# A transformer block on eight cores: the later half's maxima are added on VectorE, the first loads are split over two queues, the orders of work are drawn anew and the last unit uses two PSUM banks

**Profile.** The page is one execution under the profiler, slowest core; times in us unless marked ns, Lnnn a source line. Parts: engine busy times, 40 slices in busy tenths (PEclk is TensorE's granted clock), DMA queues, the critical chain, the costliest instruction groups (busy, mean ns, idle before and its releaser), DMA issues. The chain is left out here.

```text
span 115.8 us, 2580 instructions; the slowest of 8 cores (114.7 to 115.8 us)
## 1 busy us (share of the span) xinstructions
PE 106.7 (92%) x879; PEld 85.1 (74%) x879; DVE 77.3 (67%) x197; ACT 81.3 (70%) x191; POOL 69.6 (60%) x121
## 2 busy tenths in 40 slices
PE   5959999999999999999979999999999969999960
PEld 2425667387786676587757969998989959999950
DVE  5475999987589999780762854869997963333322
ACT  3728877979934523587778947777779958888860
POOL 7719569499999999433314052556444566575770
PEclk9999999999999999999999999999999999999997
DMA  2999996133500000000000000000000000000001
GB/s 32 198 280 307 295 349 256 37 71 71 116 0 6 0 0 0 0 6 0 0 0 6 0 0 0 6 0 0 3 0 3 6 21 24 0 0 6 0 0 45
DMA packets 3608, 6.20 MB, mean 54 GB/s; under 512 B 363, under 2 KB 2956, under 8 KB 3212
## 3 DMA queue, kind: packets, MB, share of 16 engines
q1 hardware_dynamic: 3180, 5.65, 17.4%
q10 hardware_dynamic: 416, 0.39, 1.3%
HBM read 5.00 MB, written 0.26 MB: 45 GB/s over the span
## 5 line engine op out<-in xcount | busy, mean ns | idle before, releaser
L387 POOL TENSOR_TENSOR xt<-xt,probs 128x256 f32<-128x256 f32 x33 | 24.1, 730 | 20.4 <-ACT probs L537 16.2
L688 DVE TENSOR_REDUCE mx<-banks 128x2 f32<-128x768 f32 (+3 forms) x24 | 24.5, 1043 | 4.4 <-PE banks L907 4.1
L491 ACT ACTIVATE probs<-banks 128x768 f32<-128x768 f32 (+1 forms) x24 | 20.5, 891 | 8.8 <-PE banks L926 8.8
L1004 PE MATMUL banks<-wd_raw,probs 128*128 128x128 f32 x136 | 20.9, 277 | 1.7 <-DVE probs L758 1.7
L758 DVE TENSOR_TENSOR probs<-probs,banks 128x256 f32<-128x256 f32 x34 | 14.0, 419 | 12.6 <-PE banks L1004 11.4
L537 ACT ACTIVATE probs<-banks,comb 128x128 f32<-128x128 f32 x62 | 19.3, 367 | 2.2 <-PE banks L1004 0.7
L1004 PEld LDWEIGHTS banks<-wd_raw,probs 128*128 128x128 f32 x136 | 17.9, 190 | 2.1 <-ACT probs L537 1.3
L376 POOL TENSOR_SCALAR_AFFINE_SELECT probs<-probs 128x256 f32<-128x256 f32 x32 | 12.0, 407 | 11.1 <-ACT probs L491 10.8
L904 PE MATMUL banks<-k_stack,q_stack 128*128 128x512 f32 (+1 forms) x44 | 14.9, 420 | 0.0
L926 PE MATMUL banks<-qm_stack,k_stack 128*128 128x256 f32 (+1 forms) x96 | 14.8, 288 | 0.0
L926 PEld LDWEIGHTS banks<-qm_stack,k_stack 128*128 128x128 f32 x96 | 12.6, 190 | 1.1 <-ACT probs L491 0.4
(11 more groups left out here) (138 smaller groups left out, 216.6 us busy)
## 6 DMA issues: line engine op xcount, KB each, us to landing
wg_raw<-in_wg SPq DMA_DIRECT2D x1, 1088.0 KB, 10.4
wu_raw<-in_wu SPq DMA_DIRECT2D x1, 1088.0 KB, 13.5
wd_raw<-in_wd SPq DMA_DIRECT2D x1, 1088.0 KB, 15.6
k_stack<-rot SPq DMA_DIRECT2D x4, 128.0 KB, 2.7
proj_sb<-in_proj SPq DMA_DIRECT2D x1, 277.0 KB, 5.2
xt<-in_x SPq DMA_DIRECT2D x2, 128.0 KB, 5.2
trig_sb<-in_trig ACTq DMA_DIRECT2D x1, 256.0 KB, 6.1
trig_sb<-in_trig SPq DMA_DIRECT2D x1, 256.0 KB, 7.2
```

The costliest lines, as they stand in the source:

```text
L387: pool.tensor_tensor(y, y, ye[:, n % BUFFERS, :], ALU.add).then_inc(pool_sum, 1)
L491: act.activation(probs[h][:, g % 2, 2 * p:2 * p + 2, 512 * b:512 * b + width], two_banks("col", h, g, b, p)[:, :, 0:width], ACT.Exp, scale ...
L688: v.tensor_reduce(mx_of, src, AX.X, ALU.max).then_inc(dve_rows, 1)
L1004: last = mm(bank("down", n)[:, P * t:P * (t + 1)], hid[:, n % BUFFERS, P * t:P * (t + 1)], wd_gb[:, n % NF, :], start=True, stop=True)
```

**Timings so far.**

| | before |
|---|---|
| time, median of 3 runs | 117.51 us (117.31 to 118.0) |
| the profiled execution's own time | 117.73 us |
| its span on the slowest core (core 5) | 115.8 us (all cores 114.7 to 115.8) |
| granted TensorE clock of that core | 0.994 |
| busy: PE, DVE, ACT, POOL | 106.7, 77.3, 81.3, 69.6 us |
| POOL sums of the units, L387 | 33 instructions, 24.1 us, mean 730 ns |
| DVE row maxima, L688 | 24 instructions, 24.5 us, mean 1043 ns |
| identity product of the turn, L913 | 8 instructions, 2.8 us of PE, mean 350 ns |
| warm products, L825 | 31 instructions, the last at 23.0 us |
| busy PE of 15 us in 30:45, 45:60, 60:75, 75:90, 90:105 | 15.00, 14.37, 14.86, 14.40, 13.90 us |

**Reference program.**

```python
mod = (silu(c) @ wmod).reshape(8, 6, 1, 128)              # sa, ca, ga, sb, cb, gb
ga, gb = sign(ga) * max(|ga|, 0.25), sign(gb) * max(|gb|, 0.25)
h = layernorm(x) * (1 + ca) + sa                          # x: 8 x 512 x 128, one row of 8 per core
q = gelu(rope(h @ wqr + bqr)); k = gelu(rope(h @ wkr + bkr))   # 16 heads of 8
v = gelu(h @ wkv + bkv) @ wv + bv                         # latent of 32
x = x + ga * (softmax(causal(q k^T / sqrt(8))) v @ wo + bo)
h = layernorm(x) * (1 + cb) + sb
s = sigmoid(h @ gate_w.T); top 8 of 16 of (s + expert_bias); combine = 2.826 * s / sum(s of the 8)
x = x + gb * (sum over 16 experts of combine_e * down_e(silu(gate_e h) * up_e h) + shared expert)
```

**Modification.** The diff has four parts. In the later half (h = 1) the turn tile holds the transposed maxima alone: its first product is left out, and VectorE adds the tile to `q_stack` in the new step `with_maxima`, in place of ScalarE's copy; the first half is as before. The loads of `xt` (first half), `first_sb` and `proj_sb` are each cut in two, one part on SP's queue and one on ACT's, and the first half of `trig_sb` moves from ACT's queue to SP's. The last unit's two down products go to two banks and raise a semaphore of their own each, and DVE's two final steps wait for them singly. The durations, the earliest times and all weights of the scheduler are new, it gets a term `SETTLE` for a step that follows another of its own engine, and so the orders and banks of all engines are drawn anew. The other hunks raise wait counts from 16 to 32 for the loads in two parts, and give new durations to the steps.

```diff
+        def last_down(t):
+
+            return banks[:, bank_of["down", HALVES * NF - 1][t], 0:P]
...
-                return act_turns, quad(*at) + 1
+                return (act_turns, dve_turns)[at[0]], at[1] + 1
...
             rows = x.rearrange("(n p) e -> p n e", p=P)
-            sp.dma_start(xt[:, 0:HN, :], rows[:, 0:HN, :]).then_inc(x_loaded[0], 16)
-            sp.dma_start(proj_sb[:, :], proj_in).then_inc(proj_loaded, 16)
+
+            sp.dma_start(xt[:, 0:1, :], rows[:, 0:1, :]).then_inc(x_loaded[0], 16)
+            sp.dma_start(first_sb[0:P // 2, :], first_in[0:P // 2, :]).then_inc(first_loaded, 16)
+            sp.dma_start(proj_sb[0:P // 2, :], proj_in[0:P // 2, :]).then_inc(proj_loaded, 16)
+            sp.dma_start(trig_sb[:, :, half(0)], trig[:, :, half(0)]).then_inc(trig_loaded[0], 16)
             sp.dma_start(xt[:, HN:NT, :], rows[:, HN:NT, :]).then_inc(x_loaded[1], 16)
             sp.dma_start(trig_sb[:, :, half(1)], trig[:, :, half(1)]).then_inc(trig_loaded[1], 16)
             sp.dma_start(wmod_sb[:, :], wmod_in).then_inc(wmod_loaded, 16)
...
         @block.scalar
         def _(act):
-            act.dma_start(first_sb[:, :], first_in).then_inc(first_loaded, 16)
-            act.dma_start(trig_sb[:, :, half(0)], trig[:, :, half(0)]).then_inc(trig_loaded[0], 16)
+            act.dma_start(xt[:, 1:HN, :], x.rearrange("(n p) e -> p n e", p=P)[:, 1:HN, :]).then_inc(x_loaded[0], 16)
+            act.dma_start(first_sb[P // 2:P, :], first_in[P // 2:P, :]).then_inc(first_loaded, 16)
+            act.dma_start(proj_sb[P // 2:P, :], proj_in[P // 2:P, :]).then_inc(proj_loaded, 16)
             act.wait_ge(dve_warm, 1)
             act.wait_ge(pool_ident, 2)
             act.activation(idle[:, :], ident[:, 0:1], ACT.Silu)
             act.activation(identb[:, :], ident[:, :], ACT.Copy).then_inc(act_const, 1)
...
+            def with_maxima(h, g):
+                q = quad(h, g)
+                dve.wait_ge(pe_turns, q + 1)
+                h2, g2 = divmod(q - 2, QUADS)
+                dve.wait_ge(pe_cols, col_no[h2, g2, BLOCKS[h2] - 1, PAIRS - 1] + 1)
+                v.tensor_tensor(qm_stack[:, q % 2, :], q_stack[:, g, half(h)].bitcast(F32), bank("turn", h, g)[:, 0:HT], ALU.add).then_inc(dve_turns, 1)
...
             n = HALVES * NF - 1
             dve.wait_ge(pool_sum, n)
-            dve.wait_ge(pe_down, n + 1)
             for t in range(HN):
-                cols = slice(t * P, (t + 1) * P)
-                v.scalar_tensor_tensor(out=xn[:, HN + t, :], in0=bank("down", n)[:, cols], scalar=comb[:, HN + t, NE - 1:NE],
+                dve.wait_ge(pe_last, t + 1)
+                v.scalar_tensor_tensor(out=xn[:, HN + t, :], in0=last_down(t), scalar=comb[:, HN + t, NE - 1:NE],
                                        in1=y_sum[:, HN + t, :], op0=ALU.mult, op1=ALU.add).then_inc(dve_out, 1)
...
-                mm(dst[:, 0:HT], identr[:, :], q_stack[:, g, half(h)], start=True, stop=False, skip_group_check=True)
+                if h == 0:
+                    mm(dst[:, 0:HT], identr[:, :], q_stack[:, g, half(h)], start=True, stop=False, skip_group_check=True)
                 for t in range(HN):
                     last = mm(dst[:, t * P:(t + 1) * P], mcol[:, quad(h, g) % 2, t, :], identr[:, :],
-                              start=False, stop=True, skip_group_check=True)
+                              start=h == 1, stop=True, skip_group_check=True)
                 last.then_inc(pe_turns, 1)
 
             def col_pair(h, g, b, p):
-                wait(act_turns, quad(h, g) + 1)
+                wait((act_turns, dve_turns)[h], g + 1)
                 dst = two_banks("col", h, g, b, p)
                 for j in range(2):
...
                     wait(pool_wd, n // PIECE + 1)
                 for t in range(HN):
-                    last = mm(bank("down", n)[:, P * t:P * (t + 1)], hid[:, n % BUFFERS, P * t:P * (t + 1)], wd_gb[:, n % NF, :], start=True, stop=True)
-                last.then_inc(pe_down, 1)
+                    dst = last_down(t) if n == HALVES * NF - 1 else bank("down", n)[:, P * t:P * (t + 1)]
+                    last = mm(dst, hid[:, n % BUFFERS, P * t:P * (t + 1)], wd_gb[:, n % NF, :], start=True, stop=True)
+                    if n == HALVES * NF - 1:
+                        last.then_inc(pe_last, 1)
+                if n < HALVES * NF - 1:
+                    last.then_inc(pe_down, 1)
...
+SETTLE = dict(pe=0, act=90, dve=150, pool=60, sp=0)
...
 FAVOUR = {
-    ("attend", 0): 2000, ("attend", 1): 3000, ("ckv", 0): -41750, ("ckv", 1): 11750, ("col", 0): -40250, ("col", 1): 250,
-    ("epilogue", 0): -1500, ("keys", 1): 5000, ("mask", 0): -22500, ("mask", 1): 9000, ("queries", 0): 1750, ("route", 0): 13500,
-    ("row", 0): -3250, ("row", 1): 80250, ("setup", 0): 23000, ("split", 1): 16000, ("turn", 0): 64500, ("turn", 1): -20000,
-    ("values", 0): 5250, ("values", 1): -6500, ("weigh", 0): 8500, "exp_table": 17000, "gated_weights": 11000, "gates": -7000,
-    "high_weights": 6000, "kv": -63000, "low_weights": 14250, "mods": -8750, "silu_table": -4000, "spread": -13250, "weigh": 250,
-    "wo": 15750, "zeros": 16500,
+    ("attend", 0): 16250, ("ckv", 1): -19250, ("col", 0): 17250, ("col", 1): 0, ("epilogue", 0): 1750, ("epilogue", 1): 250,
+    ("keys", 1): 45000, ("mask", 0): 5000, ("mask", 1): 20750, ("queries", 0): 3500, ("queries", 1): 4000, ("route", 0): 23250,
+    ("row", 0): 7750, ("row", 1): 42250, ("setup", 0): 1000, ("setup", 1): -1500, ("split", 0): 16750, ("split", 1): -1250,
+    ("turn", 0): -6500, ("turn", 1): 20000, ("values", 0): -16000, ("values", 1): -3250, ("weigh", 1): -5250, "exp_table": -500,
+    "gated_weights": 500, "gates": -42250, "high_weights": 16000, "kv": -16000, "low_weights": -57250, "mods": -10000, "signs": 13250,
+    "silu_table": -33250, "spread": 12500, "wo": 22000, "zeros": -8000,
 }
...
-        hid.append(add("dve", 345, ("hidden", n), gate, downs[n - 3] if n >= 3 else None, empties=gate_up))
-        downs.append(add("pe", 430, ("down", n), hid[n], gated[e // PIECE], takes=1))
+            gate = add("dve", 340, ("gated", n), gate)
+        hid.append(add("dve", 340, ("hidden", n), gate, downs[n - 3] if n >= 3 else None, empties=gate_up))
+        downs.append(add("pe", 430, ("down", n), hid[n], gated[e // PIECE], takes=1 + (n == HALVES * NF - 1)))
         if n < HALVES * NF - 1:
-            weighed.append(add("act", 500 if e else 270, ("weigh", n), downs[n], routed[h] if e else None,
+            weighed.append(add("act", 540 if e else 270, ("weigh", n), downs[n], routed[h] if e else None,
                                summed[n - 3] if n >= 3 else None, empties=downs[n]))
-            summed.append(add("pool", 690, ("sum", n), weighed[n], normed[h]))
+            summed.append(add("pool", 730, ("sum", n), weighed[n], normed[h]))
+
+    ends = add("dve", 700, ("end",), downs[-1], summed[-1])
 
     way = dict.fromkeys(time, 0)
...
-            at = max([free[eng] + switch, soonest[key]] + [end[a] + LATENCY[eng] * (a[0] != eng) for a in needs[key]])
+            at = max([free[eng] + switch, soonest[key]] + [end[a] + (SETTLE[eng] if a[0] == eng else LATENCY[eng]) for a in needs[key]])
```

More of the change, by code:

```diff
@@ L169, in adaln_block @@
         act_whi, pool_wlo = sem("act_whi"), sem("pool_wlo")
-        pe_rows, dve_rows, pool_split, pe_turns, act_turns = sem("pe_rows"), sem("dve_rows"), sem("pool_split"), sem("pe_turns"), sem("act_turns")
+        pe_rows, dve_rows, pool_split, pe_turns, act_turns, dve_turns = sem("pe_rows"), sem("dve_rows"), sem("pool_split"), sem("pe_turns"), sem("act_turns"), sem("dve_turns")
         pe_cols, act_cols, pool_masked, pe_pv = sem("pe_cols"), sem("act_cols"), sem("pool_masked"), sem("pe_pv")
@@ L177, in adaln_block @@
         pe_gu, act_th, dve_p, dve_hid = sem("pe_gu"), sem("act_th"), sem("dve_p"), sem("dve_hid")
-        pe_down, act_ye, pool_sum, dve_out = sem("pe_down"), sem("act_ye"), sem("pool_sum"), sem("dve_out")
+        pe_down, pe_last, act_ye, pool_sum, dve_out = sem("pe_down"), sem("pe_last"), sem("act_ye"), sem("pool_sum"), sem("dve_out")
         block = ctx.enter_context(nc.Block())
@@ L340, in gated_output @@
                 pool.wait_ge(pe_xT, HALVES)
-                pool.wait_ge(x_loaded[0], 16)
+                pool.wait_ge(x_loaded[0], 32)
                 pool.wait_ge(x_loaded[1], 16)
@@ L417, in _ @@
             act.activation(identr[:, :], ident[:, :], ACT.Copy).then_inc(act_const, 1)
-            act.wait_ge(first_loaded, 16)
+            act.wait_ge(first_loaded, 32)
             act.activation(cs_cols[:, :], first_sb[:, FIRST_C:FIRST_C + 1].broadcast_to([P, P]), ACT.Silu).then_inc(act_cs, 1)
@@ L761, in _ @@
                 if step[0] == "stats":
-                    dve.wait_ge(x_loaded[step[1]], 16)
+                    dve.wait_ge(x_loaded[step[1]], (32, 16)[step[1]])
                     norm_stats(xt, half_tiles(step[1]), *ln1[step[1]])
@@ L782, in _ @@
```

(71 more changed lines are left out.)

**Estimate beforehand.** TensorE was taken to set the pace from first projection to last units, with chains through other engines at both ends. Gains of 0.3 - 0.1 + 0.4 + 0.1 + 0.3 = 1.0 us gave 116.5 us, range 115.1 to 118.0 us.

**Effect.** Change in run time: -3.5%.

The changed kernel takes 113.59 us (median of 4 runs, 113.39 to 113.73) against 117.66 us before (4 runs beside it): a ratio of 0.9653, 95% interval 0.9618 to 0.9688. It is 4.07 us faster; the prediction said 1.0 us. Medians and ratios here leave out executions in which one die ran at a lower clock than the other or the time was over 1.5% above the fastest of the same kernel. Because the time is that of the slowest of eight cores, I also use the typical core: the median span over all cores and all executions that count. It is 115.1 us before and 111.1 us after.

A forecast was written before the change was run, and what follows sets the result against it.

The forecast's parts named there:

- the term for the new orders: TensorE not busy 0.14 to 1.10 us per 15 us from 45 to 105 us; refreshed durations counted as 0.3 us gain.
- The product: Later half: four identity products go, each shortening TensorE's stream by about 0.11 us; 0.4 us gain counted.
- The loads: Kernel start: half the bytes on each of two queues gains 0.3 us; cosines later on SP's queue may cost 0.1 us.
- The banks: Kernel end: two banks let DVE start before the second product, but GpSimd's sum holds it; 0.1 us gain counted.
- The way to the other side: Addition queues among DVE's row maxima; four turns each 0.5 us later lose 2 us, giving 118.5 us; chance of slower 0.18.

**Why the prediction was wrong.**

It had the direction and missed the size: 1.0 us forecast, 4.07 us measured, 113.59 us, below the range of 115.1 to 118.0 us.

**The main cause is the new order of the steps behind the attention.** With that order alone in the kernel before, and no other change, the typical core took 112.6 instead of 115.1 us; with the old order of these steps alone put back into the changed kernel it took 114.0 instead of 111.1 us. That is 2.5 and 2.9 us of 4.0 us. Both agree on the stage itself, from the last product with the values to the end: 44.0 us with the new order and 46.6 us with the old one, whichever of the two kernels it stands in. The four steps down the typical core are: the order behind the attention 115.1 to 112.6, the orders ahead of it (with the eviction on VectorE) to 111.95, the identity product and the banks to 111.4, the loads to 111.1 us.

**How the order wins.** In the feed-forward stage of the first half every unit needs two VectorE operations, 0.84 us from one unit to the next where they follow one another, and TensorE needs 1.15 us. What VectorE has over must carry the whole output chain of the later half: normalising, residual, second norm, routing. The old order did units first, and VectorE idled where it could have worked ahead. These are rows of the timeline of the kernel before:

```profile
70.75 0.42 DVE L749 SCALAR_TENSOR_TENSOR probs<-probs,banks 128x256 f32<-128x256 f32 x1 [2.02 <-ACT probs L520]
...
71.77 0.60 PE L953 MATMUL banks<-ident,trig_sb 128*128 128x128 f32 x4
...
77.30 0.42 DVE L705 TENSOR_TENSOR xt<-xn,banks 128x256 f32<-128x256 f32 x1 [0.54 <-PE banks L967]
...
90.58 0.35 DVE L720 RECIPROCAL score<-eg 128x32 f32<-128x32 f32 x1
...
91.90 0.77 DVE L736 SCALAR_TENSOR_TENSOR chosen<-eg,score 128x32 f32<-128x32 f32 x1
...
93.46 1.07 DVE L758 TENSOR_TENSOR probs<-probs,banks 128x256 f32<-128x256 f32 x3
...
94.01 0.68 PE L1004 MATMUL banks<-wd_raw,probs 128*128 128x128 f32 x4 [1.10 <-DVE probs L758]
```

and these of the kernel after:

```profile
69.08 0.60 PE L970 MATMUL banks<-ident,trig_sb 128*128 128x128 f32 x4
...
72.76 0.42 DVE L720 TENSOR_TENSOR xt<-xn,banks 128x256 f32<-128x256 f32 x1
...
86.08 1.14 PE L1022 MATMUL banks<-wd_raw,probs 128*128 128x128 f32 x8
...
87.38 0.42 DVE L773 TENSOR_TENSOR probs<-probs,banks 128x256 f32<-128x256 f32 x1
...
88.42 0.19 DVE L751 SCALAR_TENSOR_TENSOR chosen<-eg,score 128x32 f32<-128x32 f32 x1
...
89.17 1.06 PE L1022 MATMUL banks<-wd_raw,probs 128*128 128x128 f32 x8
```

The transposes back come right after the attention (69.08 against 71.77 us) and the residual at 72.76 instead of 77.30 us. VectorE is busy for 4.45 and 4.83 us of 5 from 70 to 80 us instead of 3.53 and 3.84. The old order has it full at 80 to 85 us (4.56 us) while TensorE starts 33 matmuls instead of 43 or 44. With the early output steps alone in the kernel before, TensorE's stream was full from 80 to 90 us and 1.05 us of the 2.5 us were won.

The second half of the gain is the crossing to the later half's units. The old order lets VectorE do the whole routing in one block, 90.17 to 93.53 us, and behind it three hidden products at a stretch (93.46 us). TensorE has by then put out the gate and up products of three units (89.67, 90.82 and 91.97 us), whose down products all need one of those hidden products, and waits 1.10 us. The new one puts one hidden product into the routing (87.38 us). TensorE has kept two units' down products (86.08 us) and then takes the gate and up products of three units in a row, up to 89.17 us. The routing is over at 89.37 us, and no wait is left at this place. The new order of everything behind the second norm, in which this crossing stands, is worth the other 1.45 us.

The Trainium skill, in "Perfetto Trace Analysis", section Optimization Strategies, advises for an idle matmul engine to work on the engines that hold the path. The trace agrees, and shows that it need not be a faster instruction: VectorE's work in this stage is the same, only its order is not.

**The step that failed** is the term for the new orders. The prediction counted 0.3 us for them; they brought 3.15 us of the typical core, 2.5 us behind the attention and 0.65 us ahead of it (with the eviction on VectorE). The term was read from busy time, TensorE being "not busy for 0.14 to 1.10 us in each 15 us". These rows add up to 2.47 us from 45 to 105 us; the 0.3 us was a guess, set against the thought that as much could be lost. By starts of matmuls the stage from 70 to 95 us alone had room for 28 more, 28 x 0.115 = 3.2 us. It was also a stage that the prediction did not look into: it read the start, a turn and the end.

**The product.** For the identity product that is left out of four turns the forecast was 0.4 us, from the 0.11 us between two weight loads, four times. With whole loads in both kernels, putting the product back (together with the single bank at the end) while VectorE copies the tile gives 111.95 against 111.4 us per core, 0.55 us, and 114.42 against 113.98 us in time, 0.44 us. The term was about right.

**The loads.** For the first loads in two parts the forecast was 0.3 us less 0.1 us. With whole loads in the changed kernel it took 113.98 instead of 113.59 us, so 0.4 us, and 0.3 us on the typical core. The size was about right, the path was not. In the median of the eight traced cores the statistics of x began 0.8 us earlier (3.24 against 4.07 us), but the silu of the condition 1.0 us later (4.92 against 3.93 us), and the transposes only 0.26 us earlier (7.33 against 7.59 us). They stand in TensorE's order behind the products with that silu and behind warm products, whose pace differs from core to core: on the profiled core they start 0.43 us apart until 5.91 us and the transposes at 7.79 us, on core 2 of the same execution 0.21 us apart from 4.45 us on and the transposes at 6.68 us. And the loads are no gain by themselves: with the loads alone in the old kernel it took 118.8 us against 117.7 us, and single cores stood out. On the one of these that was profiled the weights of the modulation and the gates came late, TensorE waited 1.85 us for them and then ran for 3.4 us at a granted clock of 0.50.

**The banks.** For the last unit's two banks the forecast was 0.1 us. The end of both traces is the same: GpSimd's last sum ends at 112.92 and 108.78 us, and VectorE's last steps start 0.04 us later. The trace shows no gain; the banks were not run by themselves.

**The way to the other side** was a later turn by the addition's place in VectorE's queue (0.5 us each, 2 us in all if TensorE has nothing to fill in). Half of it happened. On the profiled cores the first two of the four evictions start 1.2 us later than before (40.53 against 39.35 us and 45.10 against 43.91 us), as VectorE is still at row maxima. The other two start 0.95 and 1.5 us earlier (51.27 against 52.22 us and 55.91 against 57.41 us). The trace shows no loss from it, as TensorE had other work: it is busy for 4.95 us or more in each 5 us from 35 to 65 us.

**What to carry to other kernels.**

Count the starts of matmuls in short windows against the count of a full window, and leave out those that began before it; here 23.3 us busy of 25 (93%) hid gaps of 3.2 us. Where one engine alternates between a steady stream and a long serial chain that a later stage needs, start the chain at once, while the stream still has a lead, and break it up where the stream would run dry. Loads that are split and shifted between queues have to be judged on the slowest core, and with the last load of that queue in view, not only the first.

**What the runs showed of the hardware.**

In these traces small VectorE operations with two SBUF inputs stretch while GpSimd adds. In the kernel before, VectorE's `chosen` (128x32) took 0.77 us from 91.90 to 92.67 us, where GpSimd's sum of 0.73 us had started at 91.88 us; in the kernel after, the same operation at 88.42 us, just ahead of a sum that starts at 88.58 us, took 0.19 us. These are the sums, from the timeline of GpSimd, and one more VectorE row, of the kernel before:

```profile
80.69 0.73 POOL L387 TENSOR_TENSOR xt<-xt,probs 128x256 f32<-128x256 f32 x1 [0.42 <-ACT probs L537]
...
80.93 0.50 DVE L620 TENSOR_TENSOR root<-rstd 128x2 f32<-128x2 f32 x1
...
91.88 2.47 POOL L387 TENSOR_TENSOR xt<-xt,probs 128x256 f32<-128x256 f32 x3 [1.37 <-ACT probs L537]
```

and of the kernel after:

```profile
88.58 1.61 POOL L394 TENSOR_TENSOR xt<-xt,probs 128x256 f32<-128x256 f32 x2 [1.87 <-ACT probs L545]
```

The first sum ends at 81.42 us, and VectorE's step of the reciprocal root that started at 80.93 us (128x2, elsewhere 0.16 us) ended at 81.43 us. The Trainium skill, in "SBUF — State Buffer", section Summary: rules for kernel authors, says that of a VectorE operation with two SBUF inputs and a GpSimd operation that reads SBUF the second to issue is blocked until the first is done. Both operations named here have two SBUF inputs, and the trace agrees.

TensorE's clock fell after it had gone on again. In the old kernel with the new loads, on the one profiled core whose weights for the modulation and the gates came late, TensorE idled for 1.85 us up to 12.38 us. The granted clock was still 1.00 at 13 to 14 us, and 0.50 from 15 us to about 18 us, with TensorE busy. The loss grew after the wait: at the product with these weights the core was 1.3 us behind core 3 (12.38 against 11.07 us), and at the end 1.7 us (116.9 against 115.2 us), although it had started its projections earlier (8.03 against 8.47 us). That the wait made the clock fall is likely, but this one core alone shows it.
